# Empty rows from SBUF, transfers of 112 and 13 partitions, and slots of 128 rows in a two-layer audio tower

## The chip, the cores and the metric

The kernel runs on one core of a Trainium2 chip. The metric is the device time of one execution in microseconds; all times below are microseconds unless they are marked ns. All arithmetic is float32.

## The reference

The input x holds 8 signals of 375 channels with 512 samples. A token stage turns each channel into a vector of 256 numbers, and two layers follow, each with an attention and a mixture of experts, all added to a running sum h. Cut to what is computed (the two selections of experts are in words):

```
h = alpha * (dct(x)[:, :64] @ W + b)                       # 8 x 375 tokens, D = 256
h = h + attention0(layernorm(h))      # 16 heads of 64, rope, causal softmax, biases
h = h + moe0(layernorm(h))            # 16 experts, 128 wide, 4 per token, and a shared one
h = h + attention1(layernorm(h))      # linear attention; ends in a residual and a layernorm
h = h + moe1(layernorm(h))            # 8 experts, 1024 wide, 2 per token, and shared ones

moe0: sigmoid scores; the 4 best experts within the 2 best of 4 groups; the weights are the scores
      y = sum over chosen e of weight_e * ((silu(x @ w1_e) * (x @ w3_e)) @ w2_e) + shared(x)
attention1, per head of 16, step by step:
      S = beta_t * S + k_t * sum(v_t);  o_t = q_t @ S
      layernorm(x + o @ Wo + b_o) * ln_g + ln_b
moe1: p = softmax(x @ gate);  the 2 largest p, used as they are
      y = 0.5 * mean over shared(x) + 0.5 * sum over chosen e of p_e * ((silu(x @ w1_e) * (x @ w3_e)) @ w2_e)
```

## The kernel before

One launch runs everything on one core. The 3000 tokens are 24 tiles of 125 tokens, three to a batch; a tile has its tokens on the 125 partitions. The running sum `hidden` and the normalised rows XN stay in SBUF. Every engine has a program of its own, ordered by semaphores; between stages stands `barrier(eng, k)` (L304), at which all engines meet. The stages, in the times of the profiled execution, are:

- 0 to 88.4, tokens: cosine transform and projection. SyncE (SP) loads the constants, the weights of the first attention and the batches of x into two buffers; the last load of a batch of x waits until 18 token tiles are made (`tok_made`, L413). Behind it SP issues six small loads. GpSimd (POOL) has one memset to do here.
- 88.4 to 985.5, attention of layer 0: `walk_units` (L356) takes 64 units, each a batch and a pair of heads. The first batch and the last are straight code; the six between run in a loop. No data moves between DRAM and SBUF for this stage itself. Right after the first barrier SP starts two transfers from DRAM to DRAM that put an empty row (256 zeros and a row number that is out of bounds) into every row of two tables, `xs0_dram` for layer 0 and `xs_dram` for layer 1:

```
sp.dma_start(xs0_dram, empty_row.partition_broadcast(SLOTS0 * SR0)).then_inc(s("slots0_empty"), 16)
sp.dma_start(xs_dram, empty_row.partition_broadcast(SLOTS * SR)).then_inc(s("slots_empty"), 16)
```

- 985 to 1466, the experts of layer 0: routing, the shared expert, then 109 slots. A table has its rows sorted by expert. POOL scatters each token's row, with its own row number behind it, to a place in the expert's part of the table (`send_rows`, L1149), and each part is filled up to a whole number of slots with empty rows. A slot is 128 rows for one expert, whose number is read from a table at run time. The results go by another scatter to a table of results, and a row with a number out of bounds is left out.
- 1468 to 1751, attention of layer 1: `walk_lagged` (L323) runs six lagged steps in a pipeline over the 8 batches. The first step fetches the four expert results of each token and sums them: SP loads them into the one buffer `back0` (`load_back0`, L458 to L460, four loads of 125 partitions per batch, issued when the batch before has been summed), ScalarE (ACT) multiplies by the weights (L1028, 12 instructions), POOL adds twice (L1181, L1183).
- 1751 to 2002: the shared experts and the routing of layer 1, with POOL's scatters into `xs_dram`.
- 2002 to 2674, the slots of layer 1: 31 slots of SR = 256 rows. For each, SP loads the expert's weights in two parts (2 MB for the hidden layer, L482, and 1 MB for the results, L486) and the slot's rows (L490); TensorE turns the rows (L877), multiplies by the hidden weights in 8 units of 128 hidden numbers (L889: two products of two 128-row halves each, 256 columns), and multiplies back (L899). ACT takes the silu of each unit and VectorE (DVE) multiplies it by the other product (L1653). POOL scatters the results. Two buffers of weights, rows and results take turns.
- 2674 to the end, the tail: SP loads the two results of each token in four quarters of six tiles (L519, two loads of 125 partitions each), DVE multiplies by the gates and adds (L1666), and SP stores each quarter (L524).

The names in the profile are the program's: `arena` is the SBUF region that holds a stage's buffers, `expert_rows` and `expert_results` are the tables in DRAM, `ffn_w_dram` holds the experts' weights.

## Time and profile before

| what | value |
|---|---|
| median of 3 runs | 2753.82 (2751.45 to 2754.99) |
| the profiled execution | 2756.16 |
| its span, first to last instruction | 2754.0 |
| mean granted TensorE clock | 0.90 |
| busy share of the span: PE, DVE, ACT, POOL | 81%, 43%, 25%, 23% |
| data moved | 226.6 MB, 82 GB/s on the mean |

The profile is of one execution. Its span lies 2.2 under that execution's time, which is 2.3 over the median. PE is TensorE's matmuls, PEld its weight loads, which overlap them; SPq, POOLq and the like are the instructions of an engine's queue, such as issues of DMAs. A busy share is a mean over stages that work in quite different ways, so it says little by itself. A float32 matmul appears as two instructions in the trace, and so does its weight load.

### The profile page before, as it was taken

The page shows a single profiled execution, that of the slowest core. Times are in us where ns is not written, and L with a number is a line of the kernel's source. Part 1 is how long each engine was busy: PE and PEld are TensorE (multiplying, and loading weights), DVE is VectorE, ACT ScalarE, POOL GpSimd, SP SyncE. Part 2 cuts the span into 40 slices and gives each one's busy share as a digit, 9 for nine tenths or more (in the row PEclk, how much of TensorE's full clock was granted, in tenths as well). Part 3 has the DMA queues.
Part 4 walks back from the last instruction along what each step waited for, and adds up shares of the span by engine and source line. Part 5 has one row for each costly group of instructions (what it writes and reads, how often), then busy time and mean ns, then how long its engine had stood idle before and what let it go on. Part 6 is the DMA issues. An engine that isn't in the chain of part 4 may idle for free.

```text
span 2754.0 us, 38476 instructions
## 1 busy us (share of the span) xinstructions
PE 2224.7 (81%) x10689; PEld 1737.3 (63%) x10690; DVE 1177.5 (43%) x3544; ACT 689.0 (25%) x1707; POOL 638.0 (23%) x849
## 2 busy tenths in 40 slices
PE   5898869999999975009881667899999999999970
PEld 4576647777777762006661344566588888888860
DVE  3675547777777756004441578521111111111102
ACT  0233324343343431003332343111111122112210
POOL 0211112222222204654441333161000010001000
PEclk8999979999999977559995788799999999999985
DMA  5641164000000003224442112030045444545413
GB/s 170 60 60 60 60 60 52 0 1 0 0 1 0 1 11 133 75 76 125 118 126 67 59 53 68 3 119 17 0 164 182 167 176 163 185 162 180 155 62 118
DMA packets 112896, 226.60 MB, mean 82 GB/s; under 512 B 22133, under 2 KB 92801, under 8 KB 104371
## 3 DMA queue, kind: packets, MB, share of 16 engines
q1 hardware_dynamic: 86176, 188.60, 23.9%
q0 software_dynamic: 26640, 37.13, 4.4%
q8 instruction: 27, 0.44, 0.1%
q14 instruction: 53, 0.43, 0.1%
...
## 4 chain that ended last, share of the span: by engine, by line
PE 42%; POOL 5%; DMA 5%; issue 3%; DVE 3%; SPq 2%; POOLq 1%; ACT 1%; PEldq 0%; PEld 0%; DVEq 0%; ACTq 0%
PE bank L889 16%; PE bank L899 8%; PE bank L681 6%; DMA arena<-expert_results 4%; PE bank L772 4%; POOL expert_rows L1149 4%; PE bank L694 3%; PE bank L787 2%; POOLq L306 1%; SPq L519 1%; ACT arena L1028 1%; PE bank L764 1%; SPq L460 1%; POOL arena L1181 1%; PE bank L554 1%
## 5 line engine op out<-in xcount | busy, mean ns | idle before, releaser
L889 PE MATMUL bank<-arena 128*128 128x256 f32 x1984 | 435.3, 380 | 0.8 <-issue 0.8
L889 PEld LDWEIGHTS bank<-arena 128*128 128x128 f32 x1984 | 375.8, 191 | 51.3 <-issue 1.2
L1653 DVE TENSOR_TENSOR arena<-bank,arena 128x256 f32<-128x256 f32 x248 | 105.3, 424 | 550.9 <-ACT arena L1061 550.9
L585 PE MATMUL bank<-arena 128*125 128x384 f32 (+1 forms) x768 | 292.5, 505 | 10.4 <-issue 7.5
L622 PEld LDWEIGHTS bank<-arena 125*125 125x125 f32 x1536 | 224.6, 190 | 73.4 <-DVE normed L1334 25.3
L959 ACT ACTIVATE arena<-bank 125x125 f32<-125x125 f32 (+2 forms) x384 | 145.5, 379 | 493.4 <-PE bank L613 492.6
L1116 POOL TENSOR_TENSOR arena<-arena 125x128 f32<-125x128 f32 x192 | 89.2, 465 | 673.1 <-DVE arena L1310 673.1
L622 PE MATMUL bank<-arena 125*125 125x65 f32 (+1 forms) x1536 | 213.3, 261 | 23.4 <-DVE normed L1334 23.4
L604 PE MATMUL bank<-arena 128*125 128x125 f32 (+2 forms) x768 | 230.0, 381 | 2.0 <-DVE arena L1318 1.6
L899 PE MATMUL bank<-arena 128*128 128x256 f32 x992 | 219.2, 379 | 1.0 <-issue 1.0
L899 PEld LDWEIGHTS bank<-arena 128*128 128x128 f32 x992 | 188.4, 190 | 26.9 <-issue 1.4
L681 PE MATMUL bank<-normed_T,arena 128*128 (+1 forms) x432 | 188.2, 597 | 19.0 <-DVEq L306 17.3
L953 ACT ACTIVATE arena<-arena 125x125 f32<-125x125 f32 (+2 forms) x384 | 190.6, 497 | 41.8 <-DVE arena L1325 40.4
...
L1149 POOL DMA_INDIRECT expert_rows<-normed,row_of_choice x144 | 171.4, 1191 | 54.1 <-issue 52.0
L1325 DVE CUSTOM_DVE_ANT_0 arena<-bank,arena 125x125 f32<-125x125 f32 (+2 forms) x384 | 158.0, 412 | 46.8 <-issue 41.0
L1061 ACT ACTIVATE arena<-bank 128x256 f32<-128x256 f32 x248 | 95.3, 384 | 325.5 <-PE bank L889 325.5
L585 PEld LDWEIGHTS bank<-arena 128*125 128x125 f32 x768 | 133.1, 193 | 66.7 <-issue 15.7
L764 PE MATMUL bank<-ident,arena 128*128 128x128 f32 x218 | 43.8, 283 | 149.7 <-DMA arena<-expert_rows 131.7
L681 PEld LDWEIGHTS bank<-normed_T,arena 128*128 128x128 f32 x432 | 83.9, 195 | 120.0 <-issue 98.8
L613 PE MATMUL bank<-ident,arena 125*125 125x125 f32 x768 | 153.0, 281 | 5.6 <-issue 4.3
L803 PE MATMUL bank<-normed_T,arena 128*128 128x375 f32 (+1 forms) x256 | 111.0, 588 | 56.1 <-ACT normed_T L932 31.5
...
## 6 DMA issues: line engine op xcount, KB each, us to landing
arena<-ffn_w_dram SPq DMA_DIRECT2D x31, 2048.0 KB, 7.7
...
expert_rows<-empty_row_dram SPq DMA_DIRECT2D x1, 14006.5 KB, 249.2
arena<-expert_rows SPq DMA_DIRECT2D x109, 128.5 KB, 2.1
...
```

The lines of the kernel that those rows point to most:

```text
L585: m = pe.matmul(bank[(w.par + t) % 2][0:P, 0:UW], xtb[:, c, t * P:(t + 1) * P], win[:, c, bass.ds(w.hp * UW, UW)], start=(c == 0), stop=(c ...
L604: pe.matmul(bank[4 + g % 2][0:P, 0:(qt + 1) * P], qT[:, w.par, h, qt * P:(qt + 1) * P], kT[:, w.par, 0:(qt + 1) * P], start=True, stop=Tru ...
L613: m = pe.transpose(bank[6][0:P, j * P:(j + 1) * P], pr[:, w.par, h, o:o + P], ident[0:P, 0:P])
L622: m = pe.matmul(bank[7][0:P, g * (HD + 1):(g + 1) * (HD + 1)], ptT[:, g % 2, j * P:(j + 1) * P], vv[:, bass.ds(w.hp, 1), j, h, :].rearrang ...
L681: m = pe.matmul(bank[bk + r][:, 0:GN], w(i, c, f), XT[:, c, bass.ds((2 * gg + j) * GN, GN)], start=(c == 0), stop=(c == DC - 1))
L803: m = pe.matmul(bank[q][:, 0:N], l1w[:, kc, q, c * 128:(c + 1) * 128], XT[:, kc, bass.ds(b * N, N)], start=(kc == 0), stop=(kc == DC - 1))
L889: m = pe.matmul(bank[f % 2][:, q * SR:(q + 1) * SR], w(i, c, f), xsT[:, i, c, :], start=(c == 0), stop=(c == DC - 1))
L899: m = pe.matmul(bank[4 + 2 * i + a_][:, 0:D], shid[:, i, f, a_ * 128:(a_ + 1) * 128], w1_2(i, f), start=(f == 0), stop=(f == FC1 - 1))
L953: act.activation(pr[:, w.par, h, o:o + wd], sm[:, g % 2, 0:wd], ACT.Exp, bias=nmax[:, g % 2:g % 2 + 1], scale=-1.0).then_inc(s("exped"), 1)
L959: act.activation(ptT[:, g % 2, 0:wd], bank[6][0:P, 0:wd], ACT.Copy).then_inc(s("ptT_ready"), 1)
L1149: pool.indirect_dma_start(out=rows_dram, out_offset=bass.IndirectOffsetOnAxis(ap=places[:, k, t:t + 1], axis=0), in_=XN[:, t, :], in_offse ...
L1325: v.tensor_tensor_reduce(sm[:, g % 2, 0:wd], bank[4 + g % 2][0:P, 0:wd], mk[:, 3 * P - wd:3 * P], -SCALE, BIG, ALU.add, ALU.min, nmax[:, g ...
```

## The change

Three things change.

1. The empty rows come from SBUF. SP loads one empty row to 64 partitions (`empty_rows`, in the region of XN that is not in use yet); POOL copies it seven times beside itself, so that each partition holds 8 rows of 257 numbers, 8 KB. Once 18 token tiles are made, POOL issues four DMAs: for each table one that writes most of it in pieces of 8 rows, and one for the rest. SP's two transfers after the first barrier are gone, and the waits for them stand in front of POOL's first work after the attention of layer 0.
2. Transfers of 125 partitions are split into one of 112 and one of 13: the loads of `back0`, the loads of the tail and the stores.
3. The slots of layer 1 hold 128 rows. There are 54 instead of 31. A bank holds a pair of hidden units (`FP` = 2, four pairs per slot), each with 128 columns, where it held one with 256, so that the instructions of ACT and DVE keep their 256 columns; the results of a slot are one tile with one scatter, where they were two of each.

Of the diff the loops' ends and repeated edits are left out:

```diff
+PARTS = ((0, 112), (112, P))
...
-SR0, SR = 128, 256
+SR0, SR = 128, 128
...
+FP = 2
+PAIRS = FC1 // FP
+FIRST, REST = (0,), tuple(range(1, PAIRS))
...
+EP, ER = 64, 8
...
+        empty_rows = xn_flat[0:EP, TT * RW - ER * RW:TT * RW]
+        assert HP * UW + 2 * TB * 128 <= TT * RW - ER * RW
...
         shid = a.take(128, 2, FC1, SR)
-        ssg = a.take(128, 2, SR)
-        xs = a.take(128, 2, 2, RW)
+        ssg = a.take(128, 2, FP * SR)
+        xs = a.take(128, 2, RW)
         xsT = a.take(128, 2, DC, SR)
-        ysb = a.take(128, 2, 2, D)
...
+            sp.dma_start(empty_rows[:, 0:RW], empty_row.partition_broadcast(EP)).then_inc(s("load_empty"), 16)
...
             barrier(sp, 1)
-            sp.dma_start(xs0_dram, empty_row.partition_broadcast(SLOTS0 * SR0)).then_inc(s("slots0_empty"), 16)
-            sp.dma_start(xs_dram, empty_row.partition_broadcast(SLOTS * SR)).then_inc(s("slots_empty"), 16)
             barrier(sp, 2)
...
-                    sp.dma_start(back0[:, k], y0[:, k, bass.ds(b * TB, TB), :]).then_inc(s("back0_ready"), 16)
+                    for lo, hi in PARTS:
+                        sp.dma_start(back0[lo:hi, k], y0[lo:hi, k, bass.ds(b * TB, TB), :]).then_inc(s("back0_ready"), 16)
...
-                    sp.wait_ge(s("slot_up"), FC1 * slot - FC1)
+                    sp.wait_ge(s("slot_up"), PAIRS * slot - PAIRS)
...
-                sp.dma_start(xs[:, i], xs_dram[bass.ds(slot * SR, SR), :].rearrange("(a p) n -> p a n", p=128))\
-                    .then_inc(s(f"xs_ready{i}"), 16)
+                sp.dma_start(xs[:, i], xs_dram[bass.ds(slot * SR, SR), :]).then_inc(s(f"xs_ready{i}"), 16)
...
-            with sp.Fori(0, (SLOTS - 3) // 2) as ss_:
...
-            sp.wait_ge(s("slot_turned"), SLOTS - 2)
-            sp.wait_ge(s("place_ready"), SLOTS - 2)
-            slot_rows(SLOTS - 1, 0)
-            slot_weights(SLOTS - 1, 0)
...
-                    sp.wait_ge(s(f"y_sent{i}{a_}"), 16 * n)
+                sp.wait_ge(s(f"y_sent{i}"), 16 * (SLOTS // 2))
...
-                    sp.dma_start(back[:, k, q * 6:(q + 1) * 6, :], yv[:, k, q * 6:(q + 1) * 6, :])\
-                        .then_inc(s(f"back{q}"), 16)
+                    for lo, hi in PARTS:
+                        sp.dma_start(back[lo:hi, k, q * 6:(q + 1) * 6, :], yv[lo:hi, k, q * 6:(q + 1) * 6, :])\
+                            .then_inc(s(f"back{q}"), 16)
...
-                sp.dma_start(ov[:, q * 6:(q + 1) * 6, :], Hs[:, q * 6:(q + 1) * 6, :]).then_inc(s("stored"), 16)
-            sp.wait_ge(s("stored"), 64)
+                for lo, hi in PARTS:
+                    sp.dma_start(ov[lo:hi, q * 6:(q + 1) * 6, :], Hs[lo:hi, q * 6:(q + 1) * 6, :]).then_inc(s("stored"), 16)
+            sp.wait_ge(s("stored"), 4 * 16 * len(PARTS))
...
-                    for a_ in range(2):
-                        m = pe.transpose(bank[2 + i][:, (2 * c + a_) * 128:(2 * c + a_ + 1) * 128],
-                                         xs[:, i, a_, c * 128:(c + 1) * 128], ident[:, :])
+                    m = pe.transpose(bank[2 + i][:, c * SR:(c + 1) * SR], xs[:, i, c * 128:(c + 1) * 128], ident[:, :])
...
-                for f in units:
-                    pe.wait_ge(s("shid_ready"), slot * FC1 + f + 1)
+                for pair in units:
+                    pe.wait_ge(s("shid_ready"), slot * PAIRS + pair + 1)
                     for q, w in enumerate((w1_1, w1_3)):
-                        for c in range(DC):
-                            m = pe.matmul(bank[f % 2][:, q * SR:(q + 1) * SR], w(i, c, f), xsT[:, i, c, :],
-                                          start=(c == 0), stop=(c == DC - 1))
+                        for g in range(FP):
+                            for c in range(DC):
+                                m = pe.matmul(bank[pair % 2][:, (q * FP + g) * SR:(q * FP + g + 1) * SR],
+                                              w(i, c, pair * FP + g), xsT[:, i, c, :],
+                                              start=(c == 0), stop=(c == DC - 1))
                     m.then_inc(s("slot_up"), 1)
 
...
-                pe.wait_ge(s("ysb_ready"), 2 * slot + 2)
-                for a_ in range(2):
...
-                        m = pe.matmul(bank[4 + 2 * i + a_][:, 0:D], shid[:, i, f, a_ * 128:(a_ + 1) * 128], w1_2(i, f),
-                                      start=(f == 0), stop=(f == FC1 - 1))
+                pe.wait_ge(s("shid_ready"), (slot + 1) * PAIRS + 2)
+                pe.wait_ge(s("ysb_ready"), slot + 1)
+                for f in range(FC1):
+                    m = pe.matmul(bank[4 + i][0:SR, 0:D], shid[:, i, f, :], w1_2(i, f), start=(f == 0), stop=(f == FC1 - 1))
...
-            with pe.Fori(0, (SLOTS - 1) // 2) as ss_:
+            with pe.Fori(0, SLOTS // 2 - 1) as ss_:
...
-            slot_hidden(SLOTS - 1, 0, REST)
-            slot_result(SLOTS - 1, 0)
+            turn_rows(SLOTS - 1, 1)
+            slot_hidden(SLOTS - 2, 0, REST)
+            slot_hidden(SLOTS - 1, 1, FIRST)
+            slot_result(SLOTS - 2, 0)
+            slot_hidden(SLOTS - 1, 1, REST)
+            slot_result(SLOTS - 1, 1)
...
-                    act.wait_ge(s("back0_ready"), (b0 + 1) * (16 * TOPK0))
+                    act.wait_ge(s("back0_ready"), (b0 + 1) * (16 * TOPK0 * len(PARTS)))
...
-                for f in units:
-                    act.wait_ge(s("slot_up"), slot * FC1 + f + 1)
-                    act.activation(ssg[:, f % 2, :], bank[f % 2][:, 0:SR], ACT.Silu).then_inc(s("slot_silu"), 1)
+                for pair in units:
+                    act.wait_ge(s("slot_up"), slot * PAIRS + pair + 1)
+                    act.activation(ssg[:, pair % 2, :], bank[pair % 2][:, 0:FP * SR], ACT.Silu).then_inc(s("slot_silu"), 1)
...
-                for a_ in range(2):
-                    act.activation(ysb[:, i, a_, :], bank[4 + 2 * i + a_][:, 0:D], ACT.Copy).then_inc(s("ysb_ready"), 1)
+                act.activation(ysb[0:SR, i, :], bank[4 + i][0:SR, 0:D], ACT.Copy).then_inc(s("ysb_ready"), 1)
...
         @block.gpsimd
         def _(pool):
             pool.memset(eps[:, :], EPS).then_inc(s("eps_ready"), 1)
+            pool.wait_ge(s("load_empty"), 16)
+            pool.tensor_copy(empty_rows[:, RW:].rearrange("p (n d) -> p n d", d=RW),
+                             empty_rows[:, 0:RW].unsqueeze(1).to_broadcast([EP, ER - 1, RW])).then_inc(s("empty_made"), 1)
+            pool.wait_ge(s("empty_made"), 1)
+            pool.wait_ge(s("tok_made"), (B - 2) * TB)
+            for rows_dram, n, sent in ((xs0_dram, SLOTS0 * SR0 // EP, "slots0_empty"), (xs_dram, SLOTS * SR // EP, "slots_empty")):
+                whole, rest = n // ER, n % ER
+                mine = rows_dram.rearrange("(p n) d -> p (n d)", p=EP)
+                pool.dma_start(mine[:, 0:whole * ER * RW].rearrange("p (m d) -> p m d", d=ER * RW),
+                             empty_rows.unsqueeze(1).to_broadcast([EP, whole, ER * RW])).then_inc(s(sent), 16)
+                pool.dma_start(mine[:, whole * ER * RW:], empty_rows[:, 0:rest * RW]).then_inc(s(sent), 16)
 
...
             barrier(pool, 2)
             pool.memset(R0.ones, 1.0).then_inc(s("ones_ready"), 1)
+
+            pool.wait_ge(s("slots0_empty"), 32)
+            pool.wait_ge(s("slots_empty"), 32)
             keep_normed(1)
             barrier(pool, 3)
...
-            pool.wait_ge(s("slots0_empty"), 16)
             send_rows(TOPK0, pos_k0, xs0_dram, "rows0_sent", 0)
...
-            pool.wait_ge(s("slots_empty"), 16)
...
-                    for a_ in range(2):
-                        pool.wait_ge(s(f"y_sent{i}{a_}"), slot * 8 - 8 * i)
...
-                pool.tensor_copy(place[:, i, :], xs[:, i, :, D].bitcast(mybir.dt.uint32)).then_inc(s("place_ready"), 1)
+                pool.tensor_copy(place[:, i:i + 1], xs[:, i, D:RW].bitcast(mybir.dt.uint32)).then_inc(s("place_ready"), 1)
                 pool.wait_ge(s("place_ready"), slot + 1)
-                for a_ in range(2):
-                    pool.wait_ge(s("ysb_ready"), 2 * slot + a_ + 5)
-                    pool.sem_inc(s("unused"), 1)
-                    pool.indirect_dma_start(out=ys_dram,
-                                            out_offset=bass.IndirectOffsetOnAxis(
-                                                ap=place[:, i, a_:a_ + 1], axis=0),
-                                            in_=ysb[:, i, a_, :], in_offset=None, bounds_check=TOPK1 * B * N - 1,
-                                            oob_is_err=False).then_inc(s(f"y_sent{i}{a_}"), 16)
+                pool.sem_inc(s("unused"), 1)
+                pool.wait_ge(s("ysb_ready"), slot + 3)
+                pool.sem_inc(s("unused"), 1)
+                pool.indirect_dma_start(out=ys_dram,
+                                        out_offset=bass.IndirectOffsetOnAxis(ap=place[:, i:i + 1], axis=0),
+                                        in_=ysb[:, i, :], in_offset=None, bounds_check=TOPK1 * B * N - 1,
+                                        oob_is_err=False).then_inc(s(f"y_sent{i}"), 16)
...
-                for f in range(FC1):
-                    v.wait_ge(s("slot_silu"), slot * FC1 + f + 1)
-                    v.tensor_tensor(shid[:, i, f, :], bank[f % 2][:, SR:2 * SR], ssg[:, f % 2, :], ALU.mult)\
+                for pair in range(PAIRS):
+                    v.wait_ge(s("slot_silu"), slot * PAIRS + pair + 1)
+                    v.tensor_tensor(shid[:, i, pair * FP:(pair + 1) * FP, :].rearrange("p f n -> p (f n)"),
+                                    bank[pair % 2][:, FP * SR:2 * FP * SR], ssg[:, pair % 2, :], ALU.mult)\
                         .then_inc(s("shid_ready"), 1)
```

## Rows read from the trace of the kernel before

**Rows 1.** The page, span in 40 equal slices: data moved.

```profile
GB/s 170 60 60 60 60 60 52 0 1 0 0 1 0 1 11 133 75 76 125 118 126 67 59 53 68 3 119 17 0 164 182 167 176 163 185 162 180 155 62 118
```

**Rows 2.** Windows, one in each of two stages.

```profile
core 0: us, PE busy (x) PEld busy (x) DVE busy (x) ACT busy (x) POOL busy (x), PEclk, DMA share, GB/s
...
2006.80:2665.30 658.50, 657.48 (x3096) 578.22 (x3096) 105.27 (x248) 129.81 (x338) 64.56 (x90) 1.00 0.46 164
1604.30:1630.60 26.30, 19.29 (x62) 11.83 (x61) 21.87 (x42) 11.77 (x25) 11.54 (x6) 0.87 0.17 59
```

**Rows 3.** Windows, attention of layer 0: eight units thrice, then six.

```profile
123.00:241.40 118.40, 106.17 (x602) 84.19 (x601) 78.09 (x257) 40.52 (x105) 24.46 (x55) 0.96 0.37 59
241.40:398.90 157.50, 113.11 (x602) 88.59 (x602) 77.92 (x256) 40.71 (x105) 24.33 (x54) 0.85 0.31 60
...
501.10:603.40 102.30, 101.09 (x603) 80.54 (x602) 77.75 (x257) 40.71 (x105) 24.36 (x54) 1.00 0.00 0
...
883.20:959.10 75.90, 75.86 (x451) 60.25 (x449) 58.35 (x193) 30.42 (x79) 17.99 (x39) 1.00 0.00 1
```

**Rows 4.** Waits of 85 to 474: us in total, times, longest.

```profile
DVE arena L1331 <- issue: 20.6, 1, 20.6
```

**Rows 5.** Waits of 501 to 888.

```profile
DVE arena L1331 <- issue: 7.9, 3, 2.8
```

**Rows 6.** The page, DMA issues: count, KB each, median us to landing.

```profile
arena<-ffn_w_dram SPq DMA_DIRECT2D x31, 2048.0 KB, 7.7
...
expert_rows<-empty_row_dram SPq DMA_DIRECT2D x1, 14006.5 KB, 249.2
```

**Rows 7.** Timeline, end of the token stage: SP, PE, POOL.

```profile
71.16 0.37 SPq L400 DMA_DIRECT2D arena<-x_dram  x1
...
77.31 1.90 PE L571 MATMUL bank<-arena 128*125 128x256 f32 x8
...
88.43 1.35 POOL L1102 MEMSET arena<- 128x1500 f32 x1 [87.61 <-ACTq L306]
```

**Rows 8.** The chain, attention of layer 1: start, us, what.

```profile
1547.93 2.44 SPq L460
...
1550.56 11.42 DMA arena<-expert_results
...
1562.82 4.09 ACT arena L1028 x10
...
1570.70 2.23 POOL arena L1183
...
1574.18 2.33 SPq L460
```

**Rows 9.** The chain, one slot of layer 1.

```profile
2047.62 6.91 PE bank L899 x32
2054.53 0.44 PE bank L877 x4
2054.97 13.82 PE bank L889 x64
```

**Rows 10.** The chain, gate scores of layer 1.

```profile
1703.19 2.52 PE bank L554 x24
```

**Rows 11.** Timeline, weight loads, attention of layer 0.

```profile
500.73 0.30 PEld L604 LDWEIGHTS bank<-arena 128*125 128x125 f32 x2
```

**Rows 12.** The page, groups: count, busy us, mean ns, idle before.

```profile
L889 PEld LDWEIGHTS bank<-arena 128*128 128x128 f32 x1984 | 375.8, 191 | 51.3 <-issue 1.2
...
L1149 POOL DMA_INDIRECT expert_rows<-normed,row_of_choice x144 | 171.4, 1191 | 54.1 <-issue 52.0
```

**Rows 13.** Windows with a 128-partition load and with 125-partition loads.

```profile
56.00:57.00 1.00, 1.00 (x7) 0.85 (x6) 0.47 (x5) 0.78 (x3) 0.00 (x0) 1.00 1.05 393
2676.00:2726.00 50.00, 0.00 (x0) 0.00 (x0) 14.78 (x36) 0.00 (x0) 0.00 (x0) 0.50 0.34 120
```

**Rows 14.** Timeline of the tail: SP and DVE.

```profile
2674.14 3.34 SPq L519 DMA_DIRECT2D arena<-expert_results  x2
...
2728.27 4.96 DVE L1666 SCALAR_TENSOR_TENSOR hidden<-arena,gate_of_choice,hidden 125x256 f32<-125x256 f32 x12 [7.72 <-DMA arena<-expert_results]
```

31 lines of the change are left out of this document (16 added, 15 removed).

## The prediction

> **What bounds the kernel now.** I read the page's slices first [rows 1]: slices are 68.85 us wide, and 52 to 60 GB/s flow in slices 2 to 7, where the attention of the first layer needs no data at all. That is the filling of the two row tables. Then the windows by stage [rows 2]: in the slot stage TensorE is busy for 657.5 of 658.5 us at full clock, so it is bound by TensorE alone; in the tail only DMA works. The rest I took stage by stage.
>
> The attention does the same eight units over and over, so equal work can be laid beside itself [rows 3]: 102.3 us without traffic, 118.4 and 157.5 us in the two earlier stretches under the filling. The busy times of VectorE are equal (78.1, 77.9, 77.8), so the extra 71 us (118.4 + 157.5 - 2 x 102.3) are idle. No engine causes them: the longest is 20.6 us of VectorE at L1331 with the reason "issue" [rows 4]. The same place waits 2.8 us at most, three times, once no traffic is left [rows 5]; it is where the loop over batches turns back. I read this as instruction fetches queued behind the filling's packets. The last batch is straight code again, run for the first time and without traffic: 75.9 us for six units, 12.65 each [rows 3], so no loss.
>
> In the second layer's attention the chain [rows 8] closes on itself: SyncE issues four loads, 1.5 MB land, ScalarE scales, GpSimd adds twice, and only then the one buffer is free. From the third issue of one batch to the end of its second addition are 25.0 us (1547.93 to 1572.93), and 1.25 more until the next batch's third issue at 1574.18: 26.25 us, eight times.
>
> **Part by part, against the profiled span of 2754.0 us.**
>
> *Empty rows.* Out of the attention go the two fills. Of the 71 us I keep 6, since the new traffic may still run when the first fetches come: -65.
> What is added stands before the first barrier. SyncE issues one more small load in front of the first ones; the issue of an x load takes 0.37 us [rows 7], so +0.5. GpSimd, idle there, copies once (hidden: it has 70 us) and issues four DMAs behind the 18th token tile, the very count on which SyncE issues the last x load at 71.16 [rows 7]. The tables take 14.0 MB [rows 6] and 54 x 128 x 1028 B = 7.1 MB in 8.2 KB pieces, 2560 of them and 128 remainders. GpSimd's nearest row is the scatter: 1.19 us for 125 rows [rows 12]. By piece that is 9.5 ns, 26 us in all; by instruction it is under 5 us. So GpSimd is done between 76 and 97, while everybody else is done at 88.4, when its first memset starts [rows 7]: 0 to +9. The traffic itself, 21.1 MB at the 393 GB/s of a load on all engines [rows 13], is 54 us, until about 125. The x load of the last batch has 6.15 us from issue to its first matmul [rows 7]; behind it are the six small loads for which GpSimd waits after the barrier. If they share engines with the pieces packet by packet, GpSimd's first work is as late as the traffic's end: +37. If GpSimd writes its descriptors first and the packets follow, nothing collides. I take +9, nearer the low end, since these loads are small; the range is 0 to +40.
>
> *112 and 13.* While 125-partition loads run, the DMA share is 0.34 of 16 engines at 120 GB/s; a 128-partition load of 1.5 KB packets shows 1.05 at 393 GB/s [rows 13]. So five engines work, and sixteen could.
> For a batch of the second layer's attention, 1.5 MB at 120 GB/s are 12.8 us; at 340 GB/s (1 KB packets cost a little more per byte) 4.5. Eight issues instead of four at about 0.5 us each are 4 us, beside the transfer. The load part is 2.44 + 11.42 and the 1.25 with the two short issues ahead of them, 15.1 us; with the transfer at 4.5 and the 2.3 us around it kept, and 0.5 for more issues, it becomes 7.3. ScalarE (4.09 for ten of twelve), GpSimd (2.23 for the second of its additions) and the handovers stay [rows 8]: 18.5 us for 26.25, -7.8 per batch and -62 for eight. In the last three batches all six lags are at work and VectorE is busy for up to 21.9 us of 26.3 [rows 2], its own bound then, so I give back about 2 us in each: -57; bounds -40 (issues in a row with the transfers) and -66.
> In the tail, loads of 6 MB and stores of 3 MB run one behind the other at 120 GB/s from 2674.1 to the end, 79.9 us [rows 14]. Spread, the first quarter lands after about 7 us, a quarter follows each 4.4, and VectorE needs 4.96 for each [rows 14], so VectorE is the bound: 7 + 4 x 5.0 + a last store of 5, and some waiting of stores behind loads, 36 us: -44 (bounds -35 and -50).
> The Trainium skill ("DMA: Bandwidth & Descriptors", section on why a DMA increments its semaphore by 16) has a DMA run on the largest number of engines up to 16 that divides its slowest dimension: 5 for 125, which the 0.34 agrees with, 16 for 112 and 13 for 13, which no run here shows. The same page's rules for authors say of two transfers to disjoint partition halves "Don't bother"; by that rule both terms would be nought.
>
> *Slots of 128 rows.* 54 slots instead of 31 ((6000 + 8 x 127) / 128 and (6000 + 8 x 255) / 256): 6912 rows for 7936. A slot now costs 13.82 + 6.91 + 0.44 = 21.17 us [rows 9], 656 in all. The results keep their shape (256 columns) and halve: 3.46. Transposes halve: 0.22. The 64 matmul instructions of the hidden layer keep their count and halve their columns. Each has its own 128-column weight load, so its price is the question. From below it is half of 216 ns, 108. From above it is the length of a weight load's record, 191 ns [rows 12]. The nearest rows: 24 instructions of 8 columns, each with a load of 125 columns, take 2.52 us, 105 ns each [rows 10]; two loads for 125-column matmuls take 0.30 us together, so they start 0.30 - 0.19 = 0.11 us apart [rows 11]. Loads thus overlap each other and the matmuls, and I take 109: 6.98 us. A slot is 10.66, 54 are 576; with 4 us for seams -76 (bounds -83, and the rivals).
> What hides the rest: ScalarE's and VectorE's tiles keep 256 columns, and a pair lasts 1.74 us on TensorE (16 x 109 ns) where one unit now lasts 1.73 (8 x 216 ns), so both have the time that they have now, and there are 216 such tiles for 248. The weights are 3 MB per slot in half the time. The first 2 MB go out when the hidden layer of slot n-2 ends and are needed one slot later, 10.66 us; they land in 7.7 [rows 6] plus some 0.3 for the wait, 2.7 to spare. The other 1 MB goes out 5.2 us later (a first pair and the results) and has a slot and a half. GpSimd issues one scatter per slot where it issued two, so the slot's row load, which waits for what GpSimd does behind it, goes out sooner after a result.
>
> *Small things.* Router tables grow (96 to 192 and 248 to 432 elements): +0.7 on VectorE while TensorE waits for it. One scatter less before the last barrier -1.3, half as large first rows -0.5.
>
> **Sum:** -65 + 0.5 + 9 - 57 - 44 - 76 + 0.7 - 1.8 = -234: a span of 2520. The profiled execution took 2756.16, 2.2 over its span and 2.3 over the median shown, so 2520 is also what the median should be. About 0.2% (5.5 us) is what a measurement here can tell from no change.
>
> **Rivals.**
> *The hidden layer paces at its weight loads' 191 ns.* 64 x 0.191 + 3.68 = 15.9 us, 859 for the stage, +203 instead of -76: 2799, slower by 1.6%. It decides from about 180 ns on, where the stage has eaten all other gains. For it: the record itself. Against it: both short bursts [rows 10, 11]. 5%.
> The Trainium skill ("TensorE: Matmul & The Clock Gate", section "Back-to-back issue gap") gives 81 ns for 128 columns with weight loads in a stream where the isolated gap is 56, so loads would cost nearly half on top; by that ratio a pair would be 155 ns, an estimate, and the span some 2675. No long stream of short matmuls is in this trace, and its bursts speak against it.
> *The same in part, or weights late.* If a pair costs 150 ns (half way between 109 and 191), or if the 2 MB land in 15 us instead of 7.7 (half of the 4.3 us beyond the spare time falls on each slot), the stage is 2 to 2.6 us per slot longer: up to +140, on the mean +120 and so 2640. Against it: DMA share 0.46 in the stage [rows 2], so about 0.8 after. 9%.
> *The new filling delays the start.* +40 for +9: 2551. 15%.
> *The parts don't spread.* The two loads of a pair run one after the other on as few engines as before; then -57 and -44 fall away: 2621. 5%.
> *The fetch stalls aren't the filling's.* Then -65 falls away: 2585. For it: only first-run code stalls. Against it: the last batch. 8%.
> *As summed*, within 2485 and 2545: 58%.
>
> **Numbers.** Prediction 2520. With all bounds on the good side (-71, 0, -66, -50, -83) it is 2484, and some more for what I have not seen; the high end takes in the late start and the lost stalls: 2465 to 2610 leaves out the other three rivals, 19 in 100. Faster 0.94, same 0.01, slower 0.05.
>
> **What would show it.** Units of 12.7 us throughout the first attention, and no traffic there after about 130; the start of GpSimd's memset, 88.4 before, tells the price of the start. The DMA share in the tail near 1 and VectorE's groups back to back; the batch period in the second attention near 18.5 to 20.5. Slots 10.7 us apart with TensorE never waiting for w13. It is wrong if TensorE waits for weights in the slots, if matmuls of 128 columns stand more than 115 ns apart, or if the memset is later than 130.

## The result and the profile after

Four runs of the changed kernel took 2615.9 us in the median (2614.8 to 2617.5), four of the kernel before on the same chip 2752.6: a ratio of 0.950 (95% interval 0.949 to 0.952), or 137 us less. The forecast was 2520, so 96 us of the expected gain are missing. The profiled execution has a span of 2613.0, 141.0 under that of before. By stage, each from one barrier's last drain to the next one's (by this measure the first attention of the kernel before ends at 989.0, and not at the 985.5 of the list of stages):

| stage | before | after | difference | forecast |
|---|---|---|---|---|
| tokens | 88.4 | 180.7 | +92.3 | +9.5 |
| attention of layer 0 | 900.6 | 827.4 | -73.2 | -65 |
| routing, experts of layer 0 | 478.4 | 475.2 | -3.2 | 0 |
| attention of layer 1 | 284.0 | 237.2 | -46.8 | -57 |
| shared experts, routing of layer 1 | 250.7 | 252.8 | +2.1 | +0.7 |
| slots of layer 1 | 672.0 | 598.4 | -73.6 | -77.8 |
| tail | 79.9 | 41.3 | -38.6 | -44 |

Six rows are within 11 us of their forecast. One isn't: the start costs 92.3 where 9.5 stood, and these 83 us are most of what is missing.

The page's slices (65.3 us each) show the filling compressed into the second and third [rows 1]:

```profile
GB/s 170 210 151 1 1 1 0 1 0 1 1 0 1 0 1 12 126 75 78 113 128 123 94 90 63 61 4 126 18 0 236 314 316 313 314 314 315 314 313 147
```

GpSimd's timeline at the start [rows 7]: the four issues, then nothing until its first memset, which stood at 88.43:

```profile
71.02 1.27 POOL L1104 DMA_DIRECT2D expert_rows<-normed  x1 [64.06 <-PE bank L574]
72.28 0.60 POOL L1106 DMA_DIRECT2D expert_rows<-normed  x1
72.87 0.86 POOL L1104 DMA_DIRECT2D expert_rows<-normed  x1
73.73 0.56 POOL L1106 DMA_DIRECT2D expert_rows<-normed  x1
180.83 1.35 POOL L1121 MEMSET arena<- 128x1500 f32 x1 [106.54 <-SPq L314]
```

The waits name SyncE's queue as the releaser of that memset, which is only the engine that passed the barrier last. The instructions on the barrier's line, between 60 and 190 (count, duration in ns, start in us), show who was late:

```profile
L314 POOLq DRAIN  x1: 108276/108276/108276, 72.4 to 72.4; - x1
...
L314 ACTq DRAIN  x1: 886/886/886, 86.8 to 86.8; - x1
```

GpSimd's drain begins at 72.4 and lasts 108.3 us, to 180.7; the last of the other engines is done with its own 0.9 us of draining at 87.7. The DMA issues [rows 6] have the transfers' lengths (KB, us from issue to landing); the weights of a slot are from the page, the rest from 60 to 185:

```profile
arena<-ffn_w_dram SPq DMA_DIRECT2D x54, 2048.0 KB, 7.8
...
expert_rows<-normed POOLq DMA_DIRECT2D x1, 13878.0 KB, 73.6
expert_rows<-normed POOLq DMA_DIRECT2D x1, 6682.0 KB, 105.9
expert_rows<-normed POOLq DMA_DIRECT2D x1, 257.0 KB, 106.7
```

The last of the four, issued at 73.73, lands 106.7 us later, at 180.4. So the drain ends 0.3 us after the last of GpSimd's own DMAs has landed, and the other engines stand still until then.

Windows: the standstill, eight units of the first attention [rows 3], the slots [rows 2], the tail's loads [rows 13]:

```profile
100.00:125.00 25.00, 0.00 (x0) 0.00 (x0) 0.00 (x0) 0.00 (x0) 0.00 (x0) 0.50 1.00 205
...
330.00:432.40 102.40, 101.20 (x603) 80.64 (x602) 77.73 (x257) 40.73 (x105) 24.30 (x54) 1.00 0.00 1
...
1976.80:2561.00 584.20, 583.44 (x4410) 558.87 (x4410) 91.48 (x216) 119.09 (x322) 62.16 (x106) 1.00 0.82 307
...
2576.00:2592.00 16.00, 0.00 (x0) 0.00 (x0) 6.70 (x17) 0.00 (x0) 0.00 (x0) 0.50 1.14 219
```

In the standstill the DMA engines are fully busy at 205 GB/s and nothing else works. Eight units are at 102.4, the pace without traffic. In the slots TensorE is busy for 583.4 of 584.2 us, and VectorE and ScalarE far from it. The tail's transfers now use all engines (1.14 for 0.34), but at 219 GB/s. The longest fetch wait of the attention, at the turn of the loop [rows 4, 5] (the line is now L1348):

```profile
DVE arena L1348 <- issue: 5.3, 2, 2.8
```

The chain: a batch of the second attention [rows 8] and a slot [rows 9]:

```profile
1501.08 1.81 POOL arena L1204
1506.72 4.94 DMA arena<-expert_results
1511.69 4.90 ACT arena L1033 x12
...
1525.95 5.06 DMA arena<-expert_results
...
2003.30 7.15 PE bank L891 x64
2010.44 3.46 PE bank L901 x16
```

From the end of the additions (1502.89) to the landing (1511.66) are 8.8 us, where 15.1 were and 7.3 were forecast; these two batches follow each other by 19.2 (1506.72 to 1525.95) instead of 26.25. A slot takes 10.82: 64 hidden matmuls in 7.15, 112 ns each.

The last three batches of the second attention are slower. ScalarE's scaling of the loaded results, in two of them, and windows of the batch between and of the time just before the second scaling:

```profile
1594.13 4.89 ACT L1033 ACTIVATE arena<-arena,gate_of_choice 125x256 f32<-125x256 f32 x12
...
1617.83 4.89 ACT L1033 ACTIVATE arena<-arena,gate_of_choice 125x256 f32<-125x256 f32 x12
...
1605.10:1628.80 23.70, 18.24 (x57) 11.42 (x56) 19.43 (x42) 11.94 (x25) 11.37 (x7) 0.78 0.26 65
1614.00:1617.80 3.80, 1.62 (x7) 1.23 (x7) 3.50 (x7) 0.71 (x2) 2.06 (x2) 0.50 0.00 0
```

They follow each other by 23.7. The load is through before 1614 and ScalarE begins at 1617.8, so these batches wait for other steps; yet no engine is busy for more than 19.4 of 23.7 us.

VectorE in the tail [rows 14]:

```profile
2583.01 4.96 DVE L1683 SCALAR_TENSOR_TENSOR hidden<-arena,gate_of_choice,hidden 125x256 f32<-125x256 f32 x12 [21.83 <-DMA arena<-expert_results]
2590.23 4.96 DVE L1683 SCALAR_TENSOR_TENSOR hidden<-arena,gate_of_choice,hidden 125x256 f32<-125x256 f32 x12 [2.26 <-DMA arena<-expert_results]
2597.49 4.96 DVE L1683 SCALAR_TENSOR_TENSOR hidden<-arena,gate_of_choice,hidden 125x256 f32<-125x256 f32 x12 [2.29 <-DMA arena<-expert_results]
2603.12 4.96 DVE L1683 SCALAR_TENSOR_TENSOR hidden<-arena,gate_of_choice,hidden 125x256 f32<-125x256 f32 x12 [0.67 <-DMA arena<-expert_results]
```

The first quarter is there at 2583.0, 11.3 us after the barrier, and the next ones 7.2, 7.3 and 5.6 later; VectorE waits 2.3 us for each of two. So the loads still set the pace for most of the tail, not VectorE.

### The profile page after: what moved, and what is told of

It is laid out like the page before. It is cut to its first block, busy times and chain, and to the rows that moved or that the text cites. A ratio compares the mean times of both kernels' runs of the same rounds, so it can differ in the third digit from the quotient of the medians.

```text
span 2613.0 us, 41850 instructions
## 1 busy us (share of the span) xinstructions
PE 2128.5 (81%) x12017; PEld 1704.9 (65%) x12018; DVE 1158.4 (44%) x3512; ACT 677.5 (26%) x1690; POOL 640.4 (25%) x869
## 4 chain that ended last, share of the span: by engine, by line
PE 42%; DVE 5%; POOL 5%; issue 4%; DMA 2%; POOLq 1%; SPq 1%; ACT 1%; DVEq 0%; PEldq 0%; PEld 0%; ACTq 0%
PE bank L891 15%; PE bank L901 7%; PE bank L684 6%; PE bank L775 4%; POOL expert_rows L1171 4%; PE bank L697 3%; PE bank L790 2%; PE bank L806 1%; POOLq L314 1%; DMA arena<-expert_results 1%; PE bank L767 1%; PE bank L557 1%; DVE norm_stage L1273 1%; SPq L521 1%; ACT arena L1033 1%
## 5 line engine op out<-in xcount | busy, mean ns | idle before, releaser
L891 PE MATMUL bank<-arena 128*128 128x128 f32 x3456 | 397.4, 276 | 0.6 <-issue 0.6
L891 PEld LDWEIGHTS bank<-arena 128*128 128x128 f32 x3456 | 392.7, 193 | 1.0 <-issue 0.9
L588 PE MATMUL bank<-arena 128*125 128x384 f32 (+1 forms) x768 | 287.0, 497 | 96.1 <-POOL arena L1129 96.1
L1670 DVE TENSOR_TENSOR arena<-bank,arena 128x256 f32<-128x256 f32 x216 | 91.7, 424 | 496.3 <-ACT arena L1066 496.3
L901 PE MATMUL bank<-arena 128*128 128x256 f32 x864 | 195.5, 379 | 1.0 <-issue 1.0
L1234 POOL DMA_INDIRECT expert_results<-arena,place x54 | 52.8, 978 | 528.1 <-ACT arena L1071 528.1
L901 PEld LDWEIGHTS bank<-arena 128*128 128x128 f32 x864 | 160.0, 190 | 20.6 <-issue 1.1
L1066 ACT ACTIVATE arena<-bank 128x256 f32<-128x256 f32 x216 | 82.8, 383 | 302.0 <-PE bank L891 302.0
L1317 DVE TENSOR_TENSOR arena<-bank,normed 125x128 f32<-125x128 f32 (+1 forms) x192 | 55.9, 291 | 219.6 <-PE bank L588 219.1
## 6 DMA issues: line engine op xcount, KB each, us to landing
expert_rows<-normed POOLq DMA_DIRECT2D x1, 13878.0 KB, 73.6
```

The lines of the kernel that those rows point to most:

```text
L588: m = pe.matmul(bank[(w.par + t) % 2][0:P, 0:UW], xtb[:, c, t * P:(t + 1) * P], win[:, c, bass.ds(w.hp * UW, UW)], start=(c == 0), stop=(c ...
L891: m = pe.matmul(bank[pair % 2][:, (q * FP + g) * SR:(q * FP + g + 1) * SR], w(i, c, pair * FP + g), xsT[:, i, c, :], start=(c == 0), stop= ...
L901: m = pe.matmul(bank[4 + i][0:SR, 0:D], shid[:, i, f, :], w1_2(i, f), start=(f == 0), stop=(f == FC1 - 1))
```

## The experiments

Each ratio compares the medians of several runs with those of the kernel before, run beside them. A span is that of the one profiled execution; the runs of one kernel lie 2 to 18 us apart, where the prediction reckoned with 5.5, so small differences of spans say little. "Attention" is the stretch from GpSimd's first memset to the last drain of the second barrier (900.6 before, 827.3 after).

### What the late start is made of

**GpSimd doesn't drain at the first barrier.** The changed kernel with

```diff
-            barrier(pool, 1)
+            pool.sem_inc(phase_done, 1)
+            pool.wait_ge(phase_done, 5)
```

> The changed kernel, with GpSimd announcing its arrival at the first barrier without the drain in front; all else, the four DMAs and their place too, is left. Theory A: the drain of GpSimd waits until the DMAs that GpSimd itself issued have landed, and the 92 us by which the first attention starts late are nothing else. Then GpSimd's first memset stands near 88 us instead of 180.8, the traffic of 21.4 MB runs under the first 100 us of the attention, and the span is 2613 - 92 = 2521 plus what fetch stalls under this traffic cost, which I put at 0 to 50 us: 2521 to 2571. Theory B: GpSimd itself is busy with the descriptors of its DMAs until they are sent; then the memset stays near 175 to 181 and the span at 2605 to 2613. Theory C: the small loads that SyncE issues just before are stuck behind the pieces; then the memset moves to 88, but GpSimd's first addition of bout_rows, about 25 us behind it, waits until about 180, and the span gains a third of the 92 at most.

Span 2566.1, ratio 0.935 (0.933 to 0.936). The memset stands at 134.5, and the attention takes 827.8. The 46.3 us between 180.8 and 134.5 are the drain's. What holds GpSimd now is named by its waits:

```profile
POOL arena L1122 <- DMA dest<-dest_in_dram: 60.4, 1, 60.4
```

`dest` is the last of the six small loads that SyncE issues at 71 to 76 us; GpSimd waits for them right behind the barrier (L1119 of the changed kernel). Theories A and C each have part of the mechanism, though neither's forecast came out (88 for the memset): had there been no drain, the small loads would still have made the start 46.1 us late. That GpSimd is itself busy (B) has fallen, since it computes from 134.5 on while its pieces flow until 180.

Why the small loads take so long can be read in the changed kernel. From 110 to 115 its queues have this many packets, GpSimd's pieces first and SyncE's small loads second:

```profile
q0 software_dynamic: 120, 0.99, 96.8%
q1 hardware_dynamic: 39, 0.00, 0.6%
```

120 pieces in 5 us on 16 engines are 0.67 us for each. Five engines, as transfers of 125 partitions have here, could carry 38 small packets in that time if each waited for one piece of 8 KB; there are 39. By this estimate it is the length of the pieces that makes the small loads late; no run has shorter ones at this place.

**SyncE issues the four DMAs, before the barrier.** GpSimd's loop moves to SyncE, behind the six small loads:

```diff
             sp.dma_start(dest[:, :, :], dest_in).then_inc(s("load_rows"), 16)
+            sp.wait_ge(s("empty_made"), 1)
+            for rows_dram, n, sent in ((xs0_dram, SLOTS0 * SR0 // EP, "slots0_empty"), (xs_dram, SLOTS * SR // EP, "slots_empty")):
...
+                sp.dma_start(mine[:, whole * ER * RW:], empty_rows[:, 0:rest * RW]).then_inc(s(sent), 16)
             barrier(sp, 1)
```

> The changed kernel, with the same four DMAs issued by SyncE behind its six small loads, before the first barrier, instead of by GpSimd. Theory A and theory B: SyncE's drain waits for nothing of the kind (0.2 us in the kernel before with transfers under way), so the start is near 88 to 92 and the span 2521 to 2571, as in the run without the drain under A. Rival: SyncE can't hand over 2700 pieces at once and is held in the issue until most are sent; then the start stays late, 150 or more, and the span is over 2580.

Span 2570.5, ratio 0.937 (0.936 to 0.939): a span at the upper end of the theory, by the mechanism of the rival. SyncE's timeline (start, length of the issue):

```profile
76.87 25.37 SPq L437 DMA_DIRECT2D expert_rows<-normed  x1
...
104.90 33.56 SPq L437 DMA_DIRECT2D expert_rows<-normed  x1
```

The two rests, 64 pieces each, hold SyncE for 25.4 and 33.6 us; SyncE reaches the barrier at 138.5, and the memset stands at 138.95. On this queue it isn't a drain that waits (SyncE's takes 0.4 us) but the issue itself.

**The four DMAs behind the barrier, from GpSimd.** The loop is moved behind `load_rows` and the two memsets; the wait for `tok_made` goes:

```diff
-            pool.wait_ge(s("tok_made"), (B - 2) * TB)
-            for rows_dram, n, sent in ((xs0_dram, SLOTS0 * SR0 // EP, "slots0_empty"), (xs_dram, SLOTS * SR // EP, "slots_empty")):
...
             pool.memset(vv[:, :, :, :, HD:HD + 1], 1.0).then_inc(s("q_zero"), 1)
+            for rows_dram, n, sent in ((xs0_dram, SLOTS0 * SR0 // EP, "slots0_empty"), (xs_dram, SLOTS * SR // EP, "slots_empty")):
...
```

> The changed kernel, with GpSimd issuing its four DMAs behind the first barrier, behind its wait for the small loads and its two memsets; the drains stay. What the two runs before left over was the 46 us in which the small loads stood behind the pieces (the memset at 134.5), and the attention itself was not longer under traffic (827.8 us for 827.3). If these two, the drain and the small loads, are all that the new filling costs, then the memset stands at 88.4, the attention starts with at most 3.3 us of issues on GpSimd, and the span is 2613 - 92 = 2521 to 2525. Rival: fetches of code that runs for the first time stand behind the pieces, as they did behind the old filling (71 us in 386 us of traffic, 18%): with 104 us of traffic 19 us more, 2540. Second rival: the transfers were only hidden by the idle start, and the first batch is held up by most of the 104 us: over 2580.

Span 2524.6, ratio 0.919 (0.917 to 0.921), as the theory has it; both rivals have fallen. GpSimd's two drains (the barrier before and the one after the attention) and a window:

```profile
L314 POOLq DRAIN  x1: 41/41/41, 7.0 to 7.0; - x1
...
L314 POOLq DRAIN  x1: 895/895/895, 885.8 to 885.8; - x1
...
100.00:150.00 50.00, 47.70 (x264) 35.90 (x263) 42.09 (x137) 18.93 (x46) 16.56 (x35) 1.00 1.00 204
```

The first drain takes 41 ns, the transfers having not begun, and the second 0.9 us, since they are long done. All 21.4 MB flow in the first 110 us of the attention, at the same 204 GB/s, and TensorE is at 47.7 of 50 us meanwhile. The attention takes 831.4, 4 more than without traffic, of which 3.3 are the issues in front of GpSimd's first copy. So the filling itself can be hidden; what it cost in the changed kernel was its place.

**The same from SyncE, behind the barrier.** The four DMAs stand where the two old fills stood, behind a wait for the small loads:

```diff
             barrier(sp, 1)
+            sp.wait_ge(s("empty_made"), 1)
+            sp.wait_ge(s("load_rows"), 96)
+            for rows_dram, n, sent in ((xs0_dram, SLOTS0 * SR0 // EP, "slots0_empty"), (xs_dram, SLOTS * SR // EP, "slots_empty")):
...
```

> The changed kernel, with the same four DMAs issued by SyncE behind the first barrier and behind the small loads, where the two old fills stood. Against the run in which GpSimd issues them it changes the queue alone. Theory: the queue doesn't matter where nobody waits for it: within 5 us of that run, 2520 to 2540. Rival: in the hardware queue, as in the kernel before, fetches are held up: +19 to +71, 2540 to 2592.

Span 2519.1, ratio 0.919 (0.917 to 0.921), attention 827.1. SyncE is again held in its issues, until 150, but nobody waits for it there. The medians of the two runs, 2525.7 and 2526.4, are the same; the rival has fallen.

### What of the change is worth what

**The old filling put back**, the other two parts of the change kept (and what belongs to the new filling taken out):

```diff
             barrier(sp, 1)
+            sp.dma_start(xs0_dram, empty_row.partition_broadcast(SLOTS0 * SR0)).then_inc(s("slots0_empty"), 16)
+            sp.dma_start(xs_dram, empty_row.partition_broadcast(SLOTS * SR)).then_inc(s("slots_empty"), 16)
```

> The changed kernel with the two fills from DRAM to DRAM back after the first barrier, and no rows in SBUF; the 112 and 13 partitions and the slots of 128 rows stay. Theory A or B or C: the start comes back to 88 us (-92) and the stretch of the attention gets its stalls back (+73), so the span is 2613 - 19 = 2594: this part of the change alone costs time. Rival: the stalls were not the filling's, and the attention runs as fast as in the changed kernel; then 2521.

Span 2592.2, ratio 0.942 (0.941 to 0.944); start at 87.4, attention 897.4. The forecast from the two traces is met, and the rival falls: the stalls of the attention come and go with the old filling.

**The new filling alone**, in the kernel before, with the two lines above taken out and the lines of `empty_rows` put in as in the change:

```diff
+EP, ER = 64, 8
...
+                pool.dma_start(mine[:, whole * ER * RW:], empty_rows[:, 0:rest * RW]).then_inc(s(sent), 16)
```

> The kernel before with the empty rows from SBUF alone. The table for the slots of 256 rows is 0.9 MB larger than with 128, 4 us at the 205 GB/s of the changed kernel. Theory: 2754 + 92 + 4 - 73 = 2777 for the span, +0.8%. Rival: the parts depend on each other, and alone it gains, by up to 65.

Span 2780.0, ratio 1.011 (1.010 to 1.013). The first of the three edits by itself makes the kernel slower, by 1.1%. Its drain, with 0.9 MB more to write:

```profile
L310 POOLq DRAIN  x1: 113597/113597/113597, 73.3 to 73.3; - x1
```

113.6 us for 108.3: the drain follows the bytes. The rival, that alone it gains, has fallen.

**112 and 13 alone**, in the kernel before, with the loops over it in the loads and the stores:

```diff
+PARTS = ((0, 112), (112, P))
```

> The kernel before with the split into 112 and 13 partitions alone. From the two traces: -47 in the second attention and -39 in the tail, so the span is 2754 - 86 = 2668, ratio 0.969. Rival: part of the shorter tail belongs to the slots of 128 rows; then -47 and less.

Span 2657.2, ratio 0.967 (0.965 to 0.970). The second attention takes 238.3 and the tail 38.8, 87 us less in the two, so these gains belong to this edit alone, and the rival has fallen.

**The slots of 128 rows alone**, in the kernel before, with all of that part of the change:

```diff
-SR0, SR = 128, 256
+SR0, SR = 128, 128
+FP = 2
```

> The kernel before with the slots of 128 rows alone. From the two traces the stage of the slots is 73.6 us shorter (672.0 to 598.4): 2754 - 74 = 2680 for the span, with a slot every 10.8 us. Rival: without the split the rows and results of 54 slots cost more around the stage, and it gains under 60.

Span 2683.9, ratio 0.979 (0.976 to 0.981). The stage of the slots takes 598.3, as forecast. But the second attention takes 291.9 and the tail 83.9, 8 and 4 us more than in the profile of before, and the medians differ by 59, so that the rival (under 60) isn't ruled out; why the two stages are longer, this one trace doesn't tell.

How far the parts add up: the three differences of span from the 2754.0 of before, +26, -97 and -70, make -141, as the whole change's. That is in part chance, since the kernel before ran between 2741 and 2755 beside them. The medians against the kernel run beside each give +32, -89 and -59, -116 in all, where the whole change has -137, and the three ratios multiply to 0.958 where the whole has 0.950. So the parts account for the change but for some 20 us; that they don't depend on each other isn't shown.

### What the filling's rate and the stalls come from

**The 64 partitions at 32 to 95 instead of 0 to 63**, in the changed kernel, where the drain is the meter (GpSimd makes the copies in two halves):

```diff
-        empty_rows = xn_flat[0:EP, TT * RW - ER * RW:TT * RW]
+        empty_rows = xn_flat[32:32 + EP, TT * RW - ER * RW:TT * RW]
...
```

> The changed kernel with the 64 partitions that hold the empty rows at 32 to 95 instead of 0 to 63 (GpSimd copies in two halves); the DMAs, their bytes and place are left. The drain at the first barrier, 108.3 us for 21.4 MB at 205 GB/s, is the meter. Theory: the 205 GB/s are a limit of where the source lies in SBUF, and spread over both halves of the partitions it goes at 300 to 393 GB/s, as the loads of 128 partitions do (393 in the kernel before): 21.4 MB in 55 to 71 us, the drain ends 34 to 50 us earlier, and the span is 2563 to 2579. The Trainium skill, SBUF - State Buffer, section on the DMA port swizzle, says that partitions 0 to 63 reach 8 of 16 ports; by its map 32 to 95 reach all 16. Rival: the limit is the writing of DRAM, or the pieces; then 205 GB/s stay and the span is 2613 within 5.

Span 2568.1, ratio 0.935 (0.932 to 0.937). The drain, and a window of the traffic:

```profile
L314 POOLq DRAIN  x1: 61584/61584/61584, 71.2 to 71.2; - x1
...
80.00:110.00 30.00, 2.17 (x16) 1.57 (x14) 3.12 (x11) 1.90 (x5) 0.00 (x0) 0.59 1.02 393
```

61.6 us instead of 108.3, at 393 GB/s instead of 205, with the same DMAs, bytes and pieces. So the rate was a limit of where the source lies in SBUF. The Trainium skill ("SBUF — State Buffer", section "Door 1: The DMA port swizzle (why `[64,N]` ≈ `[32,N]`)") has a partition's number decide which of 16 ports it is reached by, with 8 ports for partitions 0 to 63; 1.9 times the rate, from a range that by the same map reaches all 16, agrees.

**Pieces of one row from SBUF**, issued by SyncE behind the barrier (span 2519.1 with pieces of eight):

```diff
-                sp.dma_start(mine[:, 0:whole * ER * RW].rearrange("p (m d) -> p m d", d=ER * RW),
-                             empty_rows.unsqueeze(1).to_broadcast([EP, whole, ER * RW])).then_inc(s(sent), 16)
+                sp.dma_start(mine[:, 0:whole, :], empty_rows[:, 0:RW].unsqueeze(1).to_broadcast([EP, whole, RW])).then_inc(s(sent), 16)
```

> The run before this one (SyncE behind the first barrier) with pieces of one row, 1028 bytes, instead of eight: same source in SBUF, same place, same queue, same bytes, eight times as many pieces. If it was the number of small packets that held up the fetches in the kernel before, the stalls come back with them: the attention is 30 to 73 us longer than 827, the span 2550 to 2594. If it was that the old fills read from DRAM, or the place, the span is within 10 us of the run with eight rows.

Span 2516.5, ratio 0.918 (0.916 to 0.920), attention 828.4. A window:

```profile
100.00:150.00 50.00, 47.88 (x266) 36.34 (x265) 41.26 (x136) 19.70 (x48) 15.62 (x33) 1.00 0.98 191
```

191 GB/s with 1028-byte pieces for 204 with 8224-byte ones, and no stalls under the first batch. From these partitions, 0 to 63, the 8 KB pieces bring 7% of rate and no time.

**8 KB pieces from DRAM**: the same place, but read from a small table in DRAM that is first copied from SBUF:

```diff
+            sp.dma_start(empty_dram, empty_rows).then_inc(s("empty_sent"), 16)
+            sp.wait_ge(s("empty_sent"), 16)
```

> The same run (2519), with the 8 KB pieces read from a small table in DRAM, into which SyncE first copies the rows from SBUF, instead of from SBUF. If a source in DRAM is what made the old filling slow and what held up the fetches, the traffic lasts far longer than 104 us and the attention takes 20 to 73 us more: 2540 to 2592. If neither comes back, it was the one row that all pieces read, and the span is 2519 within 8.

Span 2519.0, ratio 0.918 (0.916 to 0.920), attention 827.4. A window of the traffic:

```profile
100.00:170.00 70.00, 67.89 (x384) 52.12 (x383) 56.61 (x186) 27.87 (x68) 19.64 (x43) 1.00 1.02 261
```

A source in DRAM is not slow as such either.

**1 KB pieces from DRAM**, from 64 different rows of that table:

```diff
-                sp.dma_start(mine[:, 0:whole, :], empty_rows[:, 0:RW].unsqueeze(1).to_broadcast([EP, whole, RW])).then_inc(s(sent), 16)
+                sp.dma_start(mine[:, 0:whole, :], empty_dram[:, 0:RW].unsqueeze(1).to_broadcast([EP, whole, RW])).then_inc(s(sent), 16)
```

> The run that reads from a table in DRAM (span 2519 with pieces of eight rows, 250 GB/s), with pieces of one row, 1028 bytes; the 64 parts of each transfer read 64 different rows of that table, where all pieces of the old filling read one and the same row. Theory D: pieces of 1 KB from DRAM to DRAM are slow by themselves: about 60 GB/s again, 350 us of traffic, and the fetches of the loop are held up, span 2560 to 2592. Theory E: it was the one row read by all 16 engines at once: then 150 GB/s or more, traffic over before 230 us, and the span within 8 of 2519.

Span 2600.2, ratio 0.943 (0.940 to 0.946), attention 905.9; the median is 2595.4, where 8 KB pieces from DRAM gave 2522.2. Theory D: the old rate and the old stalls are back.

```profile
DVE arena L1350 <- issue: 22.5, 2, 20.0
...
100.00:200.00 100.00, 92.89 (x523) 72.21 (x522) 74.19 (x244) 37.83 (x94) 25.52 (x56) 0.97 1.01 60
200.00:302.00 102.00, 78.75 (x418) 62.24 (x419) 54.53 (x179) 27.73 (x71) 16.21 (x35) 0.88 0.96 70
```

60 and 70 GB/s, and the turn of the loop waits 20.0 us, as under the old filling (20.6). For the slow rate it takes both, small pieces and DRAM at either end; that one row was read by all pieces (theory E) was not it. The same goes for the stalls of the first batch: TensorE is busy for 92.9 of 100 us here and for 97.9 with 1 KB pieces from SBUF and with 8 KB pieces from DRAM. But most of the loss lies later, at the first turn of the loop (358 in the kernel before), and there the two faster fillings were over. Whether small pieces or DRAM alone would hold up that turn is not tested; the next run has fast traffic there.

That these waits are instruction fetches, the prediction read from the word "issue" alone. The trace of the kernel before has the fetches themselves, as packets of the queues called "instruction". Below are that queue's line from 355.5 to 357.5, the end of VectorE's 20.6 us wait, and the queue's line from 474 to 479, where nothing else is moved:

```profile
q14 instruction: 1, 0.01, 4.1%
...
358.14 0.19 DVE L1331 RECIPROCAL arena<-bank 125x6 f32<-125x6 f32 x1 [20.56 <-issue]
...
q14 instruction: 2, 0.02, 1.2%
```

From 333 to 355.5, while VectorE waits, this queue has no packet; the wait ends right behind the next one. Without traffic two such packets come within 5 us at the same place of the loop. So the waits are for fetches that come late. What keeps a packet from starting, the trace doesn't show.

**The new traffic under the loop**: SyncE's DMAs behind the barrier, held back with

```diff
+            sp.wait_ge(s("po_added"), 2 + 2 * HP)
```

so that they begin at 222.4 (I had meant 190) and flow for some 104 us.

> The run with SyncE behind the first barrier and pieces of eight rows (span 2519), with the four DMAs held back until the first batch is done, at about 190 us, so that their 104 us lie under the first round of the loop over batches, where the old filling had its longest stalls. If any full traffic under the loop's first round holds up the fetches, the attention is 20 to 60 us longer than 827 and the span 2540 to 2580. If it was the old transfer from DRAM to DRAM that held them up, the span is 2519 within 8.

Span 2532.2, ratio 0.922 (0.920 to 0.924), attention 838.9. 11.8 us come back, 7.3 of them at the loop's turn. The span lies between the two that were forecast.

```profile
DVE arena L1349 <- issue: 12.4, 2, 9.9
...
200.00:302.00 102.00, 100.54 (x598) 79.99 (x596) 75.92 (x249) 40.18 (x104) 24.37 (x54) 1.00 0.77 157
302.00:404.00 102.00, 93.45 (x543) 74.36 (x544) 71.28 (x237) 37.31 (x95) 22.58 (x50) 0.97 0.27 54
```

So a fast filling holds up the fetches too where new code is reached, 9.9 us for 2.6 at that place, but less than the old one's 20, and it is over after some 104 us instead of 386.

### What the split needs

**62 and 63 partitions instead of 112 and 13**, in the changed kernel:

```diff
-PARTS = ((0, 112), (112, P))
+PARTS = ((0, 62), (62, P))
```

> The changed kernel with the transfers split into 62 and 63 partitions instead of 112 and 13. Theory: what counts is the number of partitions of each part, as a transfer runs on the largest number of engines up to 16 that divides it: 16 for 112, 5 for 125, 2 for 62, 9 for 63. Then the half of 62 sets the pace with 2 engines: in the tail 2976 packets of 1 KB at the 46 ns that a packet took in the kernel before are 68 us where the whole took 55, and 17 us for a batch of the second attention where it took 12.8; the span is 2613 + 39 + 47 + 13 + 8 x 4 = 2744, 2700 to 2760. Rival: two transfers side by side are what gains, whatever their sizes; then 2613, within 15.

Span 2819.1, ratio 1.025 (1.022 to 1.027), slower than the kernel before. The second attention takes 354.2 (284.0 with no split) and the tail 127.9 (79.9). A window of the tail's loads, the DMA share from 2711 to 2731 in 40 slices of half a us (tenths of 16 engines), and two issues of SyncE from the chain:

```profile
2691.00:2764.00 73.00, 0.00 (x0) 0.00 (x0) 14.50 (x36) 0.00 (x0) 0.00 (x0) 0.50 0.22 68
...
DMA  6631111111111111111354652111111111111111
...
2711.27 8.62 SPq L521
...
2721.69 8.90 SPq L521
```

0.22 of 16 engines are 3.5 on the mean, less than the 5 of whole transfers, and the slices tell them apart: a tenth of 16 engines most of the time, as the theory has it for 62 partitions (2 of 16 are 0.13), with peaks of 0.6 once per pair of loads, as for 2 and 9 engines together (0.69). So the engine counts are those of the divisors, and that two transfers run side by side gains nothing. The loss was forecast too small by 75 us. The estimate let the half of 62 set the pace alone. If the two engines that carry it also carry their share of the half of 63, each has 372/2 + 378/9 = 228 packets per pair of loads, at the 46 ns of the kernel before 10.5 us; SyncE's issues of 62, each held for 8 to 9 us, are 10.4 apart (2711.27 and 2721.69). That the halves share these engines is this estimate's assumption.

## Why the prediction was wrong, step by step

**The step that failed** is the price of the start, "I take +9, nearer the low end, since these loads are small; the range is 0 to +40". It measured +92.3, outside its own bounds, with the memset at 180.8 where the prediction had named "later than 130" as a sign of being wrong. Three things were wrong in it:

- "[B]y instruction it is under 5 us. So GpSimd is done between 76 and 97". The issues do take 3.3 us. But between them and the barrier stands a drain, which I costed at nothing: it lasts until GpSimd's DMAs have landed (46.3 us of the 92, by the run without it). The trace of before gave a warning. These two pieces of its chain (start, us, what) lie on the barrier's line, L306: drains of GpSimd behind its own scatters, at the end of the row scatters of layer 0 and of the slots of layer 1 (the first begins while scatters still run, until 1226):

```profile
1209.94 19.96 POOLq L306
...
2667.71 6.41 POOLq L306
```

- "If GpSimd writes its descriptors first and the packets follow, nothing collides." They collide: the small loads, issued by 76 like the pieces, landed only at 134.5 where nothing else held the start; this is the other 46.1. The rival "the new filling delays the start" had this mechanism, but only this half of the 92.
- "21.1 MB at the 393 GB/s of a load on all engines" are "54 us", which made the rival's +37 and the bound of +40. The nearest row was a load into 128 partitions; the filling reads 64 of them, 0 to 63, and flows at 205. With the right rate (21.4 MB in 104 us; the page's KB are of 1024 bytes, so 21.1 was a little low) the same bound would have been +90. 393 it is with the rows at 32 to 95.

With 92.3 for 9.5 the sum is 2603; the other terms together miss by 10, and that is partly luck: two rows came out 11 us better than forecast, four 21 us worse.

**The stalls** (-65, measured -73.2): they were the old filling's, as I had read from the waits at L1331; the rival "the fetch stalls aren't the filling's" has fallen by the run with the old filling put back. But I had kept 6 us for the new traffic under the first fetches, and there was no such traffic: it was over before the attention began. So 6 of the 8 us beyond the forecast are a side of the late start. Where the new traffic does run beside the first batch, it costs nothing that can be seen; under the first turn of the loop it costs 11.8. That the old filling was slow is a matter of 1 KB pieces from DRAM to DRAM; why just these are slow, no run here tells.

**112 and 13**: right in mechanism. For the attention -57 was forecast within -40 and -66 and -46.8 measured; for the tail -44 within -35 and -50 and -38.6 measured. In the tail the 340 GB/s of the spread transfers was too high: the loads run at 219, and there the loads remain the bound for most of the time. In the attention most of the miss lies elsewhere. Where the load is the bound, a batch takes 19.2 for the 18.5 that were summed; but the last three take 23.7 where 20.5 was allowed (18.5 and the 2 us given back), 3.2 more in each. There all six lags are at work, the load has landed before it is needed, and VectorE, which I took for the bound, is busy for 19.4 of 23.7 us: the steps wait for each other across TensorE, VectorE and ScalarE. The rival "the parts don't spread" has fallen: the DMA share is 1.14. The Trainium skill ("DMA: Bandwidth & Descriptors", section "Why a DMA increments its semaphore by 16 and not by 1") has the engine count as the largest divisor up to 16, and the shares with 112, 125 and 62 and 63 partitions agree with it. Its rule for authors against two transfers to disjoint partition halves ("Don't bother") gives as its reason that both halves spread over all 16 engines. That isn't the case here, where the unsplit transfer runs on five, so the rule's outcome doesn't hold: 87 us come from such a split, of a number that divides badly. With 62 and 63 the split only costs.

**Slots of 128 rows**: -76 forecast, -73.6 measured. A hidden matmul takes 112 ns where I took 109; the 2 MB of weights land in 7.8 us and TensorE doesn't wait for them (0.8 us of idle time in 584). Both rivals on this part, the pace of the weight loads' records and late weights, have fallen. The records are 193 ns long all the same, so a record's length is not the distance between two.
